# A recommender's attention and cross-product tower: what the first gathers wait for, and when the last tile's dense layers take their scores

## The chip, the cores and the metric

One NeuronCore of a Trainium2 chip runs the whole kernel. The metric is the device time of one execution in microseconds (us). TensorE (PE) multiplies matrices, VectorE (DVE), ScalarE (ACT) and GpSimd (POOL) do elementwise work, and SyncE (SP), ScalarE and GpSimd issue DMA loads. SBUF is the on-chip memory of 128 partitions; PSUM, eight banks of 512 f32 per partition, takes the results of TensorE. Engines run their own instruction streams and are ordered by semaphores alone.

## The reference

For 1024 samples, 50 features, embeddings of 300, 200 keys:

```python
e = stack([tbl_f[ids[:, f]] for f in range(50)], axis=1)      # (1024, 50, 300) gathered rows
def attn_pool(x, mask, w_a, b_a, w_b):                        # twice, with two sets of weights
    score = exp((x @ w_a + b_a) @ w_b)
    score = where(mask == 0, PAD, score)
    return einsum('bne,bn->be', x, softmax(score, axis=1)[..., 0])
h  = concatenate([q1, q2], axis=1) @ w5 + b5                  # (1024, 300)
f6 = h @ w6 + b6
cross = h[:, iu] * h[:, ju] * (v @ v.T)[iu, ju]               # 44850 pairs i < j
f7 = cross @ w7 + b7                                          # (1024, 300)
out8 = concatenate([f6, f7], axis=1) @ w8 + b8
z  = einsum('bu,bku->bk', out8, r_label_embedding)            # 200 key scores a sample
h  = concatenate([z, dense_ctx], axis=1)                      # 216 columns
h  = maximum(h @ W_top1 + b_top1, 0)                          # 512
h  = maximum(h @ W_top2 + b_top2, 0)                          # 256
y  = h @ W_top3                                               # (1024, 1)
```

## The kernel before

The batch is cut into 8 tiles of 128 samples, and each tile into two half tiles of 64 for the attention. A half tile's 50 x 64 gathered rows lie in `x` as 25 groups (`XT`) of 128 rows; each group is one indirect DMA, issued by GpSimd (line 640) with the addresses that it has added itself from `ids` and `offs` (line 633). `x` has two slots, so half tiles 0 and 1 are gathered without waiting for anything but the index loads. The 25 groups form six blocks (`BLOCK`), and each block has a semaphore `x_in` that counts its landed gathers. VectorE scores each group against the two attention vectors `wv` (line 680), ScalarE sums absolute values for the mask (line 871), and then `maxima`, `swap`, `exp_weights` and `spread` make the softmax weights, and TensorE pools the rows (lines 1142 and 1145).

At the start SP issues seven small loads that all count on `att_in` (lines 556 to 559: `ids`, `offs`, `w2rep`, `w1row`, `sel`, `mask`, `ident`), then the large `stage` (line 560), then `vi` and `vj` after the first block of gathers has landed, then weights after the sixth. GpSimd waits for all seven before its first address (line 627), TensorE waits for all seven before the product that makes `wv` (line 1127). ScalarE first copies `stage` to `pick` (line 1063), then `wv` out of PSUM (line 1065), and VectorE's scores wait for that.

The middle is the cross product: for each tile 355 steps (`KT`) in which TensorE spreads features into PSUM bank `ABANK` or the one behind it (line 1284), VectorE multiplies (line 786), and TensorE accumulates against `w7` (lines 1305 to 1316). `JOIN` says at which step a tile joins; four tiles run at once for most of the time. The order of every other piece is written out by `plan()`: it gives each unit of side work a step, and all engines walk the same steps in their own streams, bound only by semaphores. The side work is the attention of later half tiles, `tail`, `join` and `fin` units, the key scores (`DOTS`: which keys VectorE scores at which step, line 807), and the `top` units, the dense layers of a tile.

A tile's key scores go to `zc[:, t, 0:200]`, with the 16 dense columns loaded behind them, 216 in all. The label embeddings `le` come in chunks of 5 keys (`ZK`), with five buffers, and `zdone` counts finished chunks, 40 a tile. The four `top` units of a tile, all in PSUM bank `MISC`, are: transposing `zc` in two halves of 108 columns (line 1236) and copying both to `zT` (line 1008); `zT` times `wt1` (line 1246) and relu to `y1`; `y1` times `wt2` and relu to `y2` (line 1017); `y2` times `wt3` (line 1240), the copy to `yrow` (line 1013) and the output load by SP. The first of them waits for all 40 chunks of its tile. Each unit of TensorE waits for ScalarE's part of the unit before it (`ready`), in the order of `UNIT`. In `plan()` a tile's `top` units come one a step after its last key and not before step 1044, so those of tiles 0 to 6 follow each other at steps 1044 to 1071 and those of tile 7 at 1089 to 1092. An f32 product of this kernel is two matmul instructions in the profile.

Of the kernel before, what the change touches and what calls it, by code (L numbers as in the profile page):

```python
# [6 lines left out]
DENSE, HID1, HID2, RANK, ATT = 16, 512, 256, 4, 8  # L7
# [59 lines left out]
ZR = 5  # L67
Z_RATE = {4: 2.8, 3: 1.6, 2: 2.4, 1: 1.7, 0: 5.0}
TAIL, TOP = 5, 4

JOINS = [4] + [2] * (BT - 1)
LAST_IN = [j - 1 for j in JOINS]
# [196 lines left out]
def plan():  # L269
# [5 lines left out]
    def place(key, s):  # L275
        while s in taken or s in lefts:
            s += 1
        taken.add(s)
        at[key] = s
        return s  # L280
# [25 lines left out]
    while t < BT:  # L306
        a = len(fin)
        if a < BT and s >= END[a] + 1 and (a == 0 or s > fin[a - 1]) and (
                a == 0 or OUT_BANK[a] != OUT8 or s > zend.get(a - 1, s)):
            fin[a] = place(("fin", a, 0), s) + 2  # L310
        if t in fin and s > fin[t]:
            credit = min(credit + Z_RATE[len(active(s + AHEAD[4]))], 8.0)
            n = min(int(credit), KEYS - done)
            credit -= n
            if n:
                dots[s] = (t, done, done + n)
            done += n
            if done == KEYS:
                zend[t] = s
                b = max(s, NSTEP + 3) + 1  # L320
                for u in range(TOP):
                    b = place(("top", t, u), b) + 1
                t, done = t + 1, 0
        s += 1
    loops = max([s, *at.values()]) + 1
# [59 lines left out]
def build(nc, t_table, t_ids, t_offs, t_le, t_w7, t_vi, t_vj, t_att, t_w5, t_w6, t_w8,  # L385
# [6 lines left out]
    with ctx:  # L392
# [15 lines left out]
        def sem(name):  # L408
            return ctx.enter_context(nc.semaphore(name))
# [76 lines left out]
        assert ends["w6T"] <= ends["full"] and ends["w1row"] <= ends["bsel"] and ends["stage"] <= ends["wins"]  # L486
        ps = ctx.enter_context(nc.psum_tensor("ps", [P, 8, 512], f32))

        att_in = sem("att_in")
        stage_in = sem("stage_in")  # L490
        v_in = sem("v_in")
# [61 lines left out]

        @block.sync
        def _(sp):
            for dst, src in ((ids[:, :], t_ids), (offs[:, :], t_offs), (w2rep[:, :, :], t_att[:, :, 0:P]),
                             (w1row[:, :, :], t_att[:, :, P:P + XW]), (sel[:, :], t_sel), (mask[:, :, :], t_mask),
                             (ident[:, :], t_ident)):
                sp.dma_start(dst, src).then_inc(att_in, 16)
# [37 lines left out]
            for s in range(-LA - ahead, LOOPS):  # L597
                while n < len(PAIR_BEGIN) and PAIR_BEGIN[n] <= s + ahead:
                    load_w7(n)
                    n += 1  # L600
                if s == first_le:
                    sp.wait_ge(unit_ev, UNIT["tail", BT - 1, TAIL - 1] + 1)
                    sp.dma_start(wt1[:, :, :], t_wt1).then_inc(dense_in, 16)
                    sp.dma_start(wt2[:, :, :], t_wt2).then_inc(dense_in, 16)
                    sp.dma_start(zc[:, :, KEYS:], t_dense.rearrange("(t p) c -> p t c", p=P)).then_inc(dense_in, 16)
                while c < BT * ZT and s >= first_le and (c < ZR or CHUNK_AT[c - ZR] <= s):
                    load_le(c)
                    c += 1
                for t in range(BT):
                    if s == UNIT_AT["top", t, TOP - 1] + 1:  # L610
                        sp.wait_ge(unit_ev, UNIT["top", t, TOP - 1] + 1)
                        sp.dma_start(out[:, t * P:(t + 1) * P], yrow[:, t % 2, :]).then_inc(y_out[t % 2], 16)
            for t in range(BT):
                if UNIT_AT["top", t, TOP - 1] + 1 >= LOOPS:
                    sp.wait_ge(unit_ev, UNIT["top", t, TOP - 1] + 1)
                    sp.dma_start(out[:, t * P:(t + 1) * P], yrow[:, t % 2, :]).then_inc(y_out[t % 2], 16)
            for n in range(2):
                sp.wait_ge(y_out[n], BT // 2 * 16)

# [1 line left out]
        def _(pool):  # L621
# [2 lines left out]
            nc.gpsimd.memset(hs[:, :, :].bitcast(f32), 0.0).then_inc(init_done, 1)  # L624
            nc.gpsimd.memset(lone_at[:, :, :], LEAST).then_inc(init_done, 1)
            nc.gpsimd.memset(neg_at[:, :, :], LEAST).then_inc(init_done, 1)
            pool.wait_ge(att_in, 7 * 16)

            for n in range(2 * BT):
                slot = n % 2  # L630
# [37 lines left out]
        def _(dve):  # L668
# [144 lines left out]
            nc.vector.memset(qT[96:CH + 1, 0, :, :], 1.0).then_inc(init_done, 1)  # L813
            dve.wait_ge(wv_ready, 1)
            dve.wait_ge(init_done, 6)
            scores(0, range(ROWS_FIRST))
            dve.wait_ge(v_in, 32)
            nc.vector.tensor_tensor(vi, vi, vj, ALU.mult).then_inc(g_step, 1)
# [41 lines left out]
        def _(act):  # L860
# [143 lines left out]

            def top_unit(t, j):
                act.wait_ge(unit_mm, UNIT["top", t, j] + 1)
                if j == 0:
                    last = nc.scalar.activation(zT[:, :, :], ps[0:108, MISC, 0:2 * P]
                                                .rearrange("p (c b) -> p c b", c=2), ACT.Copy)
# [51 lines left out]

            act.wait_ge(stage_in, 16)
            nc.scalar.activation(pick[:, :], stage[:, :], ACT.Copy).then_inc(picked, 1)
            act.wait_ge(wv_mm, 1)
            nc.scalar.activation(wv[:, :, :], ps[:, 0:2, 0:XW], ACT.Copy).then_inc(wv_ready, 1)
            act.wait_ge(wv_ready, 1)
# [57 lines left out]

        @block.tensor
        def _(pe):
            pe.wait_ge(att_in, 7 * 16)
            for head in range(2):
                last = nc.tensor.matmul(ps[:, head, 0:XW], w2rep[:, head, :], w1row[:, head, :],
                                        start=True, stop=True)  # L1130
# [35 lines left out]
            def ready(u):  # L1166
                if u > 0:
                    pe.wait_ge(unit_ev, u)
# [48 lines left out]
            def finish_out8(t):  # L1217
# [9 lines left out]
                                            stop=(c == 2))  # L1227
                last.then_inc(out8_mm, 1)

            def top_unit(t, j):  # L1230
                ready(UNIT["top", t, j])
                if j == 0:
                    pe.wait_ge(zdone, (t + 1) * ZT)
                    pe.wait_ge(dense_in, 48)
# [193 lines left out]
```

## Time and profile before

| | us |
|---|---|
| median of three timed runs | 1947.3 (1946.55 to 1951.13) |
| the profiled execution's own time | 1951.67 |
| its span in the profile | 1949.8 |
| TensorE busy | 1748.4 (90%) |
| VectorE busy | 1637.5 (84%) |
| GpSimd busy | 1265.2 (65%) |
| ScalarE busy | 925.4 (47%) |

Mean granted TensorE clock 0.958. All times of the sections below are counted from the start of the span. Busy shares are means over the whole span; the stages at its two ends look different from its middle, and the rows below are taken mostly from these.

### The profile page before, as it was taken

How to read it: one execution, taken by the hardware profiler on the slowest of the kernel's cores; microseconds unless marked ns; L12 is line 12 of the kernel's file. 1: busy time of each engine (PE TensorE's matmuls, PEld its weight loads, DVE VectorE, ACT ScalarE, POOL GpSimd, SP SyncE). 2: the span in 40 equal slices, each digit the busy share in tenths (PEclk: the TensorE clock that was granted, in tenths of full speed). 3: DMA queues.
4: the chain of work that ended last, by engine and by line, in shares of the span. 5: the costliest groups of instructions: out<-in, count | busy, mean ns of one | idle time of the engine just before them, and what ended most of it. 6: DMA issues, size and time to landing. Idle time of an engine off the chain costs nothing.

```text
span 1949.8 us, 34825 instructions
## 1 busy us (share of the span) xinstructions
PE 1748.4 (90%) x10320; PEld 1465.5 (75%) x10320; DVE 1637.5 (84%) x6277; ACT 925.4 (47%) x2490; POOL 1265.2 (65%) x1111
## 2 busy tenths in 40 slices
PE   0487899899999999999999999999999999997762
PEld 0264566566666699999999999999999998665551
DVE  5568788787887348995599879979999999999897
ACT  3446657655675355555555555555555552000120
POOL 6755576665764188899799989998989993000000
PEclk9788899999999999999999999999999999999875
DMA  6666677675655248994389849877988889999996
GB/s 184 175 215 216 198 225 197 184 210 157 187 166 153 66 129 280 306 310 150 93 293 305 293 139 311 305 235 261 303 278 261 278 267 327 402 384 403 401 394 248
DMA packets 156088, 482.01 MB, mean 247 GB/s; under 512 B 22276, under 2 KB 34528, under 8 KB 155771
## 3 DMA queue, kind: packets, MB, share of 16 engines
q1 hardware_dynamic: 124392, 412.20, 61.5%
q0 software_dynamic: 19200, 61.47, 11.3%
q10 hardware_dynamic: 12306, 6.12, 1.1%
q8 instruction: 83, 1.36, 0.3%
q14 instruction: 107, 0.87, 0.1%
HBM read 478.16 MB, written 1.54 MB: 246 GB/s over the span
## 4 chain that ended last, share of the span: by engine, by line
PE 70%; DVE 14%; issue 6%; ACT 4%; DMA 4%; POOL 3%; SPq 0%; ACTq 0%; DVEq 0%
PE ps L1305 23%; PE ps L1316 17%; PE ps L1309 12%; PE ps L1284 8%; DVE le L807 6%; DVE full L786 3%; PE ps L1145 3%; POOL x L640 2%; DMA w<-in_w 2%; DVE junkv L680 2%; PE ps L1178 2%; PE ps L1246 2%; PE ps L1266 1%; DMA le<-in_le 1%; ACT pm L923 1%
## 5 line engine op out<-in xcount | busy, mean ns | idle before, releaser
L650 POOL TENSOR_TENSOR crossL<-full,crossH 128x512 fp32r<-128x512 f32 (+1 forms) x528 | 643.6, 1236 | 146.7 <-ACT crossH L1047 140.7
L807 DVE SCALAR_TENSOR_TENSOR le<-le,ps 128x300 f32<-128x300 f32 x1600 | 654.0, 464 | 3.7 <-DMA le<-in_le 3.7
L786 DVE SCALAR_TENSOR_TENSOR full<-ps,gate,wins 128x512 f32<-128x512 f32 (+3 forms) x924 | 497.9, 562 | 180.8 <-PE ps L1284 178.9
L1316 PE MATMUL ps<-w,full 128*128 128x300 f32 x1896 | 559.2, 430 | 20.9 <-DMA w<-in_w 20.6
L1305 PE MATMUL ps<-w7H,crossH 128*128 128x300 f32 x1892 | 538.1, 302 | 0.5 <-DVE w7L L795 0.5
L1305 PE MATMUL ps<-w7L,crossH 128*128 128x300 f32 x1892 | 533.8, 300 | 0.0
L1047 ACT ACTIVATE crossH<-full 128x512 fp32r<-128x512 f32 (+1 forms) x528 | 310.3, 588 | 420.2 <-DVE full L786 345.5
L640 POOL DMA_INDIRECT x<-in_table,idx x400 | 393.3, 983 | 121.4 <-issue 115.5
L1316 PEld LDWEIGHTS ps<-w,full 128*128 128x128 f32 x1896 | 349.1, 195 | 126.7 <-DMA w<-in_w 31.5
L1305 PEld LDWEIGHTS ps<-w7L,crossH 128*128 128x128 f32 x1892 | 356.6, 188 | 13.2
L1305 PEld LDWEIGHTS ps<-w7H,crossH 128*128 128x128 f32 x1892 | 356.0, 188 | 6.1 <-DVE w7L L795 3.0
L1284 PE MATMUL ps<-hT,pick 128*128 128x256 f32 (+3 forms) x1093 | 348.5, 367 | 13.2 <-DVE full L786 7.6
L680 DVE SCALAR_TENSOR_TENSOR junkv<-x,wv 128x300 f32<-128x300 f32 x800 | 331.1, 469 | 22.8 <-DMA x<-in_table,idx 22.7
L1309 PE MATMUL ps<-w7H,crossL 128*128 128x300 f32 x1892 | 346.5, 300 | 0.0
L1309 PEld LDWEIGHTS ps<-w7H,crossL 128*128 128x128 f32 x1892 | 287.5, 188 | 0.0
L1284 PEld LDWEIGHTS ps<-hT,pick 128*128 128x128 f32 x1093 | 193.4, 194 | 73.0 <-DVE full L786 25.9
L656 POOL TENSOR_TENSOR w7L<-w,w7H 128x600 fp32r<-128x600 f32 x158 | 235.1, 1488 | 0.0
L1038 ACT ACTIVATE bsel<-ps 128x512 f32<-128x512 f32 (+3 forms) x161 | 72.9, 453 | 278.0 <-PE ps L1266 253.9
L871 ACT ACTIVATE junka<-x 128x300 f32<-128x300 f32 x400 | 180.0, 450 | 32.8 <-DMA x<-in_table,idx 21.4
L1056 ACT ACTIVATE w7H<-w 128x600 fp32r<-128x600 f32 x265 | 182.9, 690 | 1.8 <-DMA w<-in_w 1.0
L807 DVE DVE_READ_ACCUMULATOR le<-le,ps 128x1 f32 x1600 | 138.6, 87 | 0.0
L795 DVE TENSOR_TENSOR w7L<-w,w7H 128x600 fp32r<-128x600 f32 x107 | 123.4, 1153 | 0.0
(99 smaller groups left out, 977.5 us busy)
## 6 DMA issues: line engine op xcount, KB each, us to landing
le<-in_le SPq DMA_DIRECT2D x320, 750.0 KB, 4.9
w<-in_w SPq DMA_DIRECT2D x521, 300.0 KB, 4.8
x<-in_table,idx POOLq DMA_INDIRECT x400, 3.6
wins<-rows_out ACTq DMA_DIRECT2D x7, 640.0 KB, 4.5
stage<-in_pick SPq DMA_DIRECT2D x1, 1502.0 KB, 6.4
w<-in_w SPq DMA_DIRECT2D x2, 703.1 KB
rows_out<-qT ACTq DMA_DIRECT2D x7, 150.0 KB
h<-in_vi SPq DMA_DIRECT2D x1, 710.0 KB, 5.1
```

The source lines that it names most:

```text
L640: nc.gpsimd.indirect_dma_start(out=x[:, slot, t, 0:EMB], out_offset=None, in_=t_table, in_offset=bass.IndirectOffsetOnAxis(ap=idx[:, slot, ...
L650: nc.gpsimd.tensor_tensor(crossL[:, p % NH, 0:n], full[:, ring(p, 0, len(active(p)))], crossH[:, p % NH, 0:n].bitcast(f32), ALU.subtract). ...
L656: nc.gpsimd.tensor_tensor(w7L[:, r % HS, :, :], w7[:, m % WS, :, :], w7H[:, r % HS, :, :].bitcast(f32), ALU.subtract).then_inc(low_w7_pool, 1)
L680: last = nc.vector.scalar_tensor_tensor(junkv[:, 2 * ((t + slot) % 2) + head, :], x[:, slot, t, 0:EMB], 1.0, wv[:, head, 0:EMB], ALU.mult, ...
L786: last = nc.vector.scalar_tensor_tensor(full[:, ring(p, n, w)].rearrange("p (t b) -> p t b", b=P), ps[:, ABANK + BUNCH_OF[p] % 2, shared(p ...
L807: last = nc.vector.scalar_tensor_tensor(le[:, c % ZR, k % ZK, :], le[:, c % ZR, k % ZK, :], 1.0, ps[:, OUT_BANK[t], 0:EMB], ALU.mult, ALU. ...
L1047: nc.scalar.activation(crossH[:, p % NH, 0:n], full[:, ring(p, 0, len(active(p)))], ACT.Copy).then_inc(high, 1)
L1056: nc.scalar.activation(w7H[:, r % HS, :, :], w7[:, m % WS, :, :], ACT.Copy).then_inc(high_w7, 1)
L1284: last = nc.tensor.matmul(ps[:, ABANK + BUNCH_OF[p] % 2, shared(p, n, w)] .rearrange("p (t b) -> p t b", b=P), lhs, hT2[:, at, c, :], star ...
L1305: nc.tensor.matmul(ps[:, ACC + SLOT[t], 0:EMB], crossH[:, s % NH, cols(n, 1)], w, start=(s == JOIN[t] and w is wh), stop=False)
L1309: last = nc.tensor.matmul(ps[:, ACC + SLOT[t], 0:EMB], crossL[:, s % NH, cols(n, 1)], wh, start=False, stop=(s == END[t] - 1))
L1316: last = nc.tensor.matmul(ps[:, ACC + SLOT[t], 0:EMB], full[:, ring(s, n, 1)], w7[:, m % WS, k, :], start=(s == JOIN[t]), stop=(s == END[t ...
```

## The change

Two edits. The first: `ids` and `offs` get a semaphore of their own, `ids_in`, and GpSimd waits for these two loads. The other five stay on `att_in`, so TensorE waits for five; VectorE and ScalarE get a wait for the five. The second: tile 7 has five `top` units. The first waits for 22 chunks (110 keys), transposes the first 108 columns into `ABANK`, and ScalarE copies them to `zT[:, 0]`. The second multiplies these with the first half of `wt1` into `MISC`, then waits for all chunks and transposes the second 108 columns into `ABANK`. The third adds the product with the second half of `wt1`. The rest is as it was. In `plan()` the first of them is placed after tile 6's last unit and after the step at which 110 keys are scored (step 1072), the others behind the last key.

```diff
+FIRST_KEYS = -(-108 // ZK) * ZK
@@ plan()
-                for u in range(TOP):
+                if t == BT - 1:
+
+                    b = max(b_, min(a for a in dots if dots[a][0] == t and dots[a][2] >= FIRST_KEYS) + 1)
+                    place(("top", t, 0), b)
+                    b = max(s, b) + 1
+                for u in range(t == BT - 1, TOP + (t == BT - 1)):
                     b = place(("top", t, u), b) + 1
+                b_ = b
@@ block.sync
-            for dst, src in ((ids[:, :], t_ids), (offs[:, :], t_offs), (w2rep[:, :, :], t_att[:, :, 0:P]),
+            for dst, src in ((ids[:, :], t_ids), (offs[:, :], t_offs)):
+                sp.dma_start(dst, src).then_inc(ids_in, 16)
+            for dst, src in ((w2rep[:, :, :], t_att[:, :, 0:P]),
...
-                    if s == UNIT_AT["top", t, TOP - 1] + 1:
+                    if t < BT - 1 and s == UNIT_AT["top", t, TOP - 1] + 1:
...
-            for t in range(BT):
-                if UNIT_AT["top", t, TOP - 1] + 1 >= LOOPS:
-                    sp.wait_ge(unit_ev, UNIT["top", t, TOP - 1] + 1)
-                    sp.dma_start(out[:, t * P:(t + 1) * P], yrow[:, t % 2, :]).then_inc(y_out[t % 2], 16)
+            t = BT - 1
+            sp.wait_ge(unit_ev, UNIT["top", t, TOP] + 1)
+            sp.dma_start(out[:, t * P:(t + 1) * P], yrow[:, t % 2, :]).then_inc(y_out[t % 2], 16)
@@ block.gpsimd
-            pool.wait_ge(att_in, 7 * 16)
+            pool.wait_ge(ids_in, 2 * 16)
@@ block.vector, before scores(0, ...)
+            dve.wait_ge(att_in, 5 * 16)
@@ block.scalar, top_unit
+                if t == BT - 1 and j < 2:
+                    nc.scalar.activation(zT[:, j, :], ps[0:108, ABANK, j * P:(j + 1) * P], ACT.Copy).then_inc(unit_ev, 1)
+                    return
+                j -= t == BT - 1
@@ block.scalar, between the copies to pick and wv
+            act.wait_ge(att_in, 5 * 16)
@@ block.tensor
-            pe.wait_ge(att_in, 7 * 16)
+            pe.wait_ge(att_in, 5 * 16)
...
+            def last_keys(j):
+
+                t = BT - 1
+                if j == 0:
+                    pe.wait_ge(product, NSTEP)
+                    pe.wait_ge(zdone, t * ZT + FIRST_KEYS // ZK)
+                    pe.wait_ge(dense_in, 48)
+                else:
+                    for m in range(HID1 // P):
+                        nc.tensor.matmul(ps[:, MISC, m * P:(m + 1) * P], wt1[:, 0, m * P:(m + 1) * P],
+                                         zT[:, 0, :], start=(m == 0), stop=False, skip_group_check=True)
+                    pe.wait_ge(zdone, (t + 1) * ZT)
+                nc.tensor.transpose(ps[0:108, ABANK, j * P:(j + 1) * P], zc[:, t, j * 108:(j + 1) * 108],
+                                    ident[:, :]).then_inc(unit_mm, 1)
@@ top_unit
+                if t == BT - 1 and j < 2:
+                    last_keys(j)
+                    return
+                j -= t == BT - 1
+                if t == BT - 1 and j == 1:
+                    for m in range(HID1 // P):
+                        last = nc.tensor.matmul(ps[:, MISC, m * P:(m + 1) * P], wt1[:, 1, m * P:(m + 1) * P],
+                                                zT[:, 1, :], start=False, stop=(m == HID1 // P - 1), skip_group_check=True)
+                    last.then_inc(unit_mm, 1)
+                    return
```

## Rows read from the trace of the kernel before

**Rows 1.** The page: busy us by engine, and the chain that ended last by engine.
```profile
PE 1748.4 (90%) x10320; PEld 1465.5 (75%) x10320; DVE 1637.5 (84%) x6277; ACT 925.4 (47%) x2490; POOL 1265.2 (65%) x1111
...
PE 70%; DVE 14%; issue 6%; ACT 4%; DMA 4%; POOL 3%; SPq 0%; ACTq 0%; DVEq 0%
```
**Rows 2.** Line 640, the gathers: ns min/median/max of an issue, and issue to landing.
```profile
L640 POOL DMA_INDIRECT x<-in_table,idx x400: 942/946/2098, 6.7 to 611.1; - x134
...
DMA to landing us min/median/max: 2.8/3.6/5.6
```
**Rows 3.** The chain that ended last, 0 to 130 us: start, us, what.
```profile
4.24 1.90 DMA ident<-in_ident
...
70.53 2.83 DMA x<-in_table,idx
...
95.51 6.38 PE ps L1178 x12
...
119.25 1.52 PE ps L1178 x6
```
**Rows 4.** Timeline, 0 to 15 us: start, us, what [idle before it <- its releaser].
```profile
0.75 0.40 SPq L559 DMA_DIRECT2D ids<-in_ids  x1
...
1.21 0.42 SPq L559 DMA_DIRECT2D offs<-in_offs  x1
...
6.20 0.24 POOL L633 TENSOR_TENSOR idx<-ids,offs 128x25 int32<-128x25 int32 x1 [4.61 <-DMA ident<-in_ident]
6.73 1.10 POOL L640 DMA_INDIRECT x<-in_table,idx  x1 [0.28 <-POOL idx L633]
...
11.13 2.71 ACT L1063 ACTIVATE pick<-stage 128x3004 fp32r<-128x3004 f32 x1 [9.09 <-DMA stage<-in_pick]
...
13.74 0.65 ACT L1065 ACTIVATE wv<-ps 128x602 f32<-128x602 f32 x1
...
14.87 0.47 DVE L680 SCALAR_TENSOR_TENSOR junkv<-x,wv 128x300 f32<-128x300 f32 x1 [13.74 <-DMA x<-in_table,idx]
```
**Rows 5.** Windows near the end: us, each engine's busy us, clock, DMA share, GB/s.
```profile
1910.00:1936.00 26.00, 0.00 (x0) 0.00 (x0) 26.00 (x135) 0.00 (x0) 0.00 (x0) 0.50 0.82 325
```
**Rows 6.** Timeline from the last key on.
```profile
1936.10 0.08 DVE L807 DVE_READ_ACCUMULATOR le<-le,ps 128x1 f32 x1
...
1936.29 0.64 PE L1236 MATMUL ps<-ident,zc 128*108 128x128 f32 x2 [31.29 <-issue]
1936.97 0.38 ACT L1008 ACTIVATE zT<-ps 108x256 f32<-108x256 f32 x1 [31.66 <-PE ps L1236]
...
1937.40 3.78 PE L1246 MATMUL ps<-zT,wt 108*128 108x128 f32 x16 [0.47 <-ACT zT L1008]
...
1948.26 0.26 SPq L616 DMA_DIRECT2D out_y<-yrow  x1
```
**Rows 7.** Windows of the first 11 us.
```profile
0.70:3.00 2.30, 0.00 (x0) 0.00 (x0) 0.27 (x1) 1.28 (x1) 0.85 (x5) 1.00 0.36 95
...
8.00:11.10 3.10, 0.55 (x2) 0.00 (x0) 0.00 (x0) 0.00 (x0) 2.36 (x3) 1.00 0.92 371
```
**Rows 8.** Timeline of VectorE: the scores that waited for a block of gathers.
```profile
22.58 0.47 DVE L680 SCALAR_TENSOR_TENSOR junkv<-x,wv 128x300 f32<-128x300 f32 x1 [3.54 <-DMA x<-in_table,idx]
...
35.17 0.47 DVE L680 SCALAR_TENSOR_TENSOR junkv<-x,wv 128x300 f32<-128x300 f32 x1 [1.94 <-DMA x<-in_table,idx]
```
**Rows 9.** Timeline of ScalarE: the end of tile 6's dense layers.
```profile
1905.04 0.27 ACT L1013 ACTIVATE yrow<-ps 1x128 f32<-1x128 f32 x1 [0.69 <-PE ps L1240]
```
**Rows 10.** Line 1246, the dense layers' products: ns min/median/max of one.
```profile
L1246 PE MATMUL ps<-y,wt x128: 274/275/582, 1842.7 to 1945.8; 128*128 128x128 f32 x128
```
**Rows 11.** A window of the prologue.
```profile
97.00:100.00 3.00, 3.00 (x7) 2.02 (x7) 0.00 (x0) 0.00 (x0) 2.17 (x3) 0.50 0.44 133
```
**Rows 12.** A window of the last stage of the cross product.
```profile
1745.00:1850.00 105.00, 80.13 (x336) 56.58 (x334) 95.43 (x463) 7.96 (x26) 0.00 (x0) 0.92 1.01 398
```
**Rows 13.** The chain that ended last, 1740 to 1850 us.
```profile
1788.12 7.95 DMA w<-in_w
```

More of the change, by code:

```diff
@@ L487, in build @@
         ps = ctx.enter_context(nc.psum_tensor("ps", [P, 8, 512], f32))
+        ids_in = sem("ids_in")
         att_in = sem("att_in")
```

## The prediction

> **What bounds the kernel now.** I read the busy shares and the chain that ended last first, because they say whether two small edits can matter at all. TensorE is busy 90% of a span of 1949.8 us and carries 70% of the chain [rows 1]. Neither edit touches TensorE's long middle part, so I read the two ends, where TensorE is idle: windows of the first 105 and the last 86 us, then the timelines inside them.
>
> At the start GpSimd issues the gathers. An issue takes 0.946 us in the median [rows 2], and fifty of them, for the first two half tiles, run from 6.73 us [rows 4] to the last at 70.53 [rows 3], 1.30 us from one to the next without a gap for anything else, and the chain follows them all the way: over the landing of `ident` at 4.24 + 1.90 = 6.14 us, through the gathers, to the landing of the fiftieth [rows 3]. The first gather waits for all seven loads of `att_in`, though it reads only `ids` and `offs`, issued at 0.75 and 1.21 us [rows 4].
>
> At the end VectorE scores keys without a pause (26.00 busy of 26.00 us, 135 instructions, two a key, so 0.385 us a key), and TensorE has no instruction there and a granted clock of 0.50 [rows 5]. After the last key the dense layers of tile 7 run as one chain of 1949.8 - 1936.2 = 13.6 us, no step beside another [rows 6].
>
> **The gather edit.** It removes five loads from POOL's wait. The window 0.70 to 3.00 moves 2.30 x 95 GB/s = 218 KB, which is `ids` and `offs` (200 and 12.5 KB of 1024 bytes) to the byte [rows 7]; so the bytes of both are in SBUF by 3.0, and what is left is their notice. `ident` needs 1.90 us from issue to notice [rows 3]; `offs` at the same rate is there at 1.21 + 1.90 = 3.11, and `ids`, larger but 0.46 earlier, at about the same time. I take 3.2, against 6.14: 2.9 us. From below: if the notice takes a gather's median of 3.6 us [rows 2], `ids` comes at 4.35 and 1.8 us are left. From above: notice at the last byte, 3.1 us.
>
> Does it reach the end? The gathers are bound by their issue, each following the one before, so all fifty move. But the DMA engines are not free at that moment: from 8.0 to 11.1 us, while the 1502 KB of `stage` come in, their share is 0.92 at 371 GB/s [rows 7]. Gathers 2.9 us earlier are 2.3 more of them (154 KB each) ahead of the end of `stage`: 0.36 MB at 371 GB/s, 1.0 us. `stage` then lands at 12.1 instead of 11.1, and behind its 2.71 us copy and the 0.65 us copy of `wv` on ScalarE VectorE's first score starts at up to 15.9 instead of 14.87 [rows 4]. That is covered: the second block of scores began at 22.58 only because its gathers had landed then, after 3.54 us of waiting [rows 8], and now lands at 19.7, while the ten instructions of the first block (4.1 us) end at 20.0. The 0.3 us is made up at the later blocks; the fifth alone waited 1.94 us [rows 8]. If the cover were gone, the price would be this 1.0 us, and the sum 3.9.
> The Trainium skill (Trainium Kernel Development and Optimization, § Key Constraints) has the rule behind this: loads issued from several engines run on the same 16 DMA engines and interleave, and a second issuer saves only issue time. The trace agrees, and here the issue time is what binds, so the sum by the rule is the same.
>
> The other waits. `vi` and `vj` are released by the first block's landing and move earlier by up to 2.9 us; they can delay the second block by some us, under the same idle time. VectorE and ScalarE get a wait for five `att_in` loads ahead of their first use of `wv`, and TensorE's falls from seven to five: `ident` is still the last of the five, and `wv` is ready at 14.4, behind `stage` [rows 4], so nothing queued behind these waits is later. SP issues the same loads in the same order. Behind the fiftieth gather everything is ordered by semaphores and nothing by absolute time: the weight loads are released by the landing of the sixth block, `w7` and `le` loads by TensorE, GpSimd and VectorE. I let 2.9 us pass through the remaining 1865 us unchanged.
>
> **The tail edit.** Tile 7's first unit now takes 108 scores. Its first 110 are done at 1936.2 - 90 x 0.385 = 1901.5, but tile 6's chain ends with its `yrow` copy at 1905.04 + 0.27 = 1905.31 [rows 9], so the unit starts then: one transpose, one copy, then four products into `MISC` (8 matmul instructions, since each f32 product is two) on an engine that is idle until 1936. SP's `le` loads and VectorE don't wait for them, and the last output load stood behind SP's loop before too. They take 2 to 3 us of an idle stretch of 31 us and cost nothing.
>
> After the last key there is one transpose instead of two, one copy of 108x128 instead of 108x256, and 8 matmuls instead of 16; from there on all is the same. Of the 16 in 3.78 us [rows 6] one lasts 0.582 at this clock, the longest of the line [rows 10] (16 at an even 0.236 would be the other reading), so a further one adds (3.78 - 0.58) / 15 = 0.213 us, and 8 fewer save 1.70, or 1.89 by the other reading. The transpose saves a third of its 0.64, 0.21, by the same pipelining; the copy of 256 columns took 0.38 [rows 6], one of 128 took 0.27 [rows 9]: 0.11. Together 2.0 us, at least the matmuls' 1.7, at most 1.89 + 0.32 + 0.11 = 2.3.
>
> **Sum.** 2.9 + 2.0 = 4.9 us. The profiled execution took 1951.67 us (1949.8 and 1.87 around it), which makes 1946.8 for one like it. It lies 4.4 us above the median of the three timed runs, 1947.3; from the median the forecast is 1942.4 us, 0.25% less. A measurement of this kernel tells about 0.3% (5.8 us) from no change, so the likeliest verdict is "within", if only just.
>
> **Rivals.**
> (a) The clock. In the prologue TensorE's granted clock moves between 0.5 and 1.0 (1.2 and 2.4 GHz): it is 0.50 in 97 to 100 us [rows 11], where twelve products took 6.38 us, while six like them took 1.52 at 119.25 [rows 3]; twelve cost 3.04 or 6.38. The same pieces now come 2.9 us earlier; if the rise falls on another piece, 3.3 us are won or lost: 1939.1 or 1945.7. For it: the three runs differ by 4.6 us with nothing changed. Against it: the idle stretch ahead, in which the clock fell, is as long as it was.
> The Trainium skill (TensorE: Matmul & The Clock Gate, § What's actually happening) says that the gate's watch runs free of the kernel's start, so the same work meets it at another phase each time; by that rule this is a scatter of every execution, and the median stays at 1942.4. No row of one execution can show that.
> (b) The gather gain is eaten: the late `wv`, or the weight loads around 45 to 60 us, hold the second half tile where it was. The tail alone is left: 1945.3. For it: one gather issue took 2.098 us instead of 0.946 [rows 2]. Against it: those loads are released by a gather's landing and move along.
> (c) The tail gain doesn't come, because TensorE's restart or a semaphore behind the last scores costs more than its matmuls: 1944.4. Against it: the gaps in [rows 6] are 0.04 to 0.05 us.
> (d) Slower. Between 1745 and 1850 us the DMA engines are full (share 1.01) [rows 12] and the chain waits for single loads; the one at 1788.12, 7.95 us [rows 13], is one of five such for `w7`, and two for `le` are as long. SP issues both kinds in one order, each behind a wait for its buffer. If 2.9 us change which load stands behind which, a sixth wait for `w7` can fall on the chain: 1947.3 - 4.9 + 8.0 = 1950.4. It decides from that sixth wait on. For it: a wait comes only in whole loads. Against it: all releases move together, and full DMA engines finish the same bytes in the same time.
>
> **How the numbers follow.** Forecast 0.62, (a) 0.14 (half each way), (b) 0.10, (c) 0.06, (d) 0.08. The bounds of the terms give 1.8 + 1.7 = 3.5 to 3.1 + 2.3 = 5.4 us, and the scatter of such a median adds 1 to 2 us: 1940.1 to 1945.3 for the forecast alone. The range takes in both ways of (a), (b) and (c): 1938.5 to 1947.3; (d) and the ends of the scatter lie outside. Faster by over 0.3% is below 1941.5: a third of the forecast's 0.62, the good half of (a), and a little scatter of the rest, 0.33 together. Slower by over 0.3% is above 1953.1, (d) with more than one load: 0.04. Within: 0.63.
>
> **What the profile after would show.** The `idx` addition at about 3.2 instead of 6.20 and the fiftieth gather at about 67.6; `pick` starting up to 1 us later; the first products of the long middle 3 us earlier; a transpose and eight matmuls in the idle stretch after 1900; and 11.6 instead of 13.6 us between the last key and the end. The prediction is wrong if the fiftieth gather has not moved, or moved and the scores behind it have not; if the tail after the last key is still over 13 us; or if the stretch between the fiftieth gather and the last key differs by more than 2 us from before, which would say that 1865 us of ordered work don't simply pass a shift on.

## The result

The kernel after took 1943.85 us in the median of 21 runs (1939.92 to 1949.73), the kernel before 1948.36 (1944.45 to 1954.22): a ratio of 0.9977, 95% interval 0.9968 to 0.9986. That is 0.23% or 4.5 us less, where 0.25% and 4.9 us were forecast. The profiled execution after took 1942.32 us with a span of 1940.3.

The first gathers. Timeline of the kernel after, 0 to 16 us: start, us, what, and in brackets the idle time before it and its releaser. It answers to [rows 4].

```profile
3.36 0.24 POOL L643 TENSOR_TENSOR idx<-ids,offs 128x25 int32<-128x25 int32 x1 [1.77 <-DMA offs<-in_offs]
3.88 1.10 POOL L650 DMA_INDIRECT x<-in_table,idx  x1 [0.28 <-POOL idx L643]
...
12.26 2.71 ACT L1078 ACTIVATE pick<-stage 128x3004 fp32r<-128x3004 f32 x1 [10.23 <-DMA stage<-in_pick]
...
13.26 0.33 SPq L573 DMA_DIRECT2D h<-in_vi  x1
...
15.56 0.47 DVE L690 SCALAR_TENSOR_TENSOR junkv<-x,wv 128x300 f32<-128x300 f32 x1 [14.44 <-ACT wv L1081]
```

The address addition starts at 3.36 us instead of 6.20. The cost shows too: `pick` starts 1.13 us later and VectorE's first score 0.69 us later. The second block of scores (VectorE's timeline, answering to [rows 8]) hides it:

```profile
20.40 0.55 DVE L690 SCALAR_TENSOR_TENSOR junkv<-x,wv 128x300 f32<-128x300 f32 x1 [0.69 <-DMA x<-in_table,idx]
```

VectorE is there 0.69 us before the gathers, so the late start costs nothing. The chain that ended last, 0 to 130 us of after, answers to [rows 3]:

```profile
1.20 2.08 DMA offs<-in_offs
...
67.31 2.84 DMA x<-in_table,idx
...
83.42 4.18 PE ps L1161 x48
...
90.80 3.31 PE ps L1194 x12
```

`offs` needs 2.08 us to its notice and is now the releaser; the fiftieth gather is issued 3.22 us earlier than at 70.53, 2.84 by the shorter wait and 0.4, by luck of the execution, by fewer slow issues. Then comes something that is not the change: the twelve products take 3.31 us where they took 6.38.

The tail. Timeline of TensorE and ScalarE after tile 6's last unit and after the last key, answering to [rows 6, 9]:

```profile
1902.34 0.32 PE L1258 MATMUL ps<-ident,zc 128*108 128x128 f32 x1 [0.36 <-ACT yrow L1028]
...
1903.03 1.16 PE L1255 MATMUL ps<-zT,wt 108*128 108x128 f32 x8 [0.37 <-ACT zT L1019]
...
1928.62 0.08 DVE L817 DVE_READ_ACCUMULATOR le<-le,ps 128x1 f32 x1
...
1928.76 0.46 PE L1258 MATMUL ps<-ident,zc 128*108 128x128 f32 x1 [24.57 <-DVE le L817]
1929.25 0.28 ACT L1019 ACTIVATE zT<-ps 108x128 f32<-108x128 f32 x1 [26.27 <-PE ps L1258]
...
1929.58 2.07 PE L1269 MATMUL ps<-zT,wt 108*128 108x128 f32 x8 [0.37 <-ACT zT L1019]
...
1932.88 3.79 PE L1287 MATMUL ps<-y,wt 128*128 128x128 f32 x16 [1.23 <-ACT y L1032]
```

The first half lies in idle time. Behind the last key eight matmuls take 2.07 us at half clock, which is 0.582 + 7 x 0.213; the copy takes 0.28 instead of 0.38 and the transpose 0.46 instead of 0.64. From the last key to the end of the span: 1940.3 - 1928.7 = 11.6 us, against 1949.8 - 1936.18 = 13.6.

The two spans differ by 9.5 us, twice what the change is worth. Milestones of the two executions split it; "f7(t)" is ScalarE's copy of tile t's finished cross product:

| point | before | after | after earlier by |
|---|---|---|---|
| fiftieth gather issued | 70.53 | 67.31 | 3.22 |
| half tile 1's exponentials | 77.25 | 74.04 | 3.21 |
| first `h` out of PSUM | 101.91 | 94.14 | 7.77 |
| f7(0) | 732.86 | 723.20 | 9.66 |
| f7(6) | 1748.09 | 1738.51 | 9.58 |
| last key | 1936.18 | 1928.70 | 7.48 |
| end of span | 1949.8 | 1940.3 | 9.5 |

The gather edit's 3.2 us arrive at 74 us. Between there and f7(0) the profile of after gains 6.4 us more, by TensorE's clock, as is shown below: 4.6 us by the first `h`, and 1.9 behind it, where before has a granted clock of 0.56 in 110 to 120 us with TensorE busy all the time, and after 1.00. From f7(0) to f7(6), over 1000 us, the lead stays within 0.1 us: ordered work does pass a shift on. The stage with full DMA engines then loses 2.1 us, with five waits for `w7` and two for `le` on the chain in both, of other lengths (7.04 to 8.86 us instead of 6.57 to 7.95 for `w7`). The tail gives 2.0.

### The profile page after: what moved, and what is told of

It reads as the page before. It is cut to its first block, busy times and chain, and to the rows that moved or that the text cites. A ratio compares the mean times of both kernels' runs of the same rounds, so it can differ in the third digit from the quotient of the medians.

```text
span 1940.3 us, 34829 instructions
## 1 busy us (share of the span) xinstructions
PE 1745.3 (90%) x10320; PEld 1465.5 (76%) x10320; DVE 1637.5 (84%) x6277; ACT 925.6 (48%) x2491; POOL 1264.8 (65%) x1111
## 3 DMA queue, kind: packets, MB, share of 16 engines
q0 software_dynamic: 19200, 61.47, 11.2%
## 4 chain that ended last, share of the span: by engine, by line
PE 64%; DVE 21%; issue 5%; DMA 4%; ACT 3%; POOL 3%; ACTq 0%; SPq 0%; DVEq 0%; POOLq 0%
PE ps L1346 21%; PE ps L1357 17%; DVE le L817 12%; PE ps L1350 10%; PE ps L1325 8%; DVE full L796 5%; PE ps L1161 3%; POOL x L650 2%; DVE junkv L690 2%; DMA w<-in_w 2%; PE ps L1194 2%; DMA le<-in_le 1%; PE ps L1307 1%; DVE w7L L805 1%; ACT pm L934 1%
## 5 line engine op out<-in xcount | busy, mean ns | idle before, releaser
L817 DVE DVE_READ_ACCUMULATOR le<-le,ps 128x1 f32 x1600 | 134.5, 84 | 0.0
L805 DVE TENSOR_TENSOR w7L<-w,w7H 128x600 fp32r<-128x600 f32 x107 | 123.3, 1152 | 0.0
```

The source lines that it names most:

```text
L817: last = nc.vector.scalar_tensor_tensor(le[:, c % ZR, k % ZK, :], le[:, c % ZR, k % ZK, :], 1.0, ps[:, OUT_BANK[t], 0:EMB], ALU.mult, ALU. ...
```

## The experiments

Every run was timed against the kernel before on its own chip, so ratios are to be compared and not times. All but `warm_tail2` had 7 to 12 runs. The columns of a window row are the stretch, its us, the busy us (instructions) of PE, PE's weight loads, DVE, ACT and POOL, then the granted TensorE clock as a share of 2.4 GHz, the DMA share and GB/s.

### Each edit alone

```diff
# gather_only: on the kernel before
-            for dst, src in ((ids[:, :], t_ids), (offs[:, :], t_offs), (w2rep[:, :, :], t_att[:, :, 0:P]),
+            for dst, src in ((ids[:, :], t_ids), (offs[:, :], t_offs)):
+                sp.dma_start(dst, src).then_inc(ids_in, 16)
+            for dst, src in ((w2rep[:, :, :], t_att[:, :, 0:P]),
-            pool.wait_ge(att_in, 7 * 16)
+            pool.wait_ge(ids_in, 2 * 16)
# and the waits for five; tail_only: the kernel after with these lines undone
```

> The index loads' own semaphore, without the tail edit. Theory of the forecast: the fiftieth gather is issued at about 67.5 us instead of 70.5, the wait in front of the first being shorter by 2.8 us, and this passes to the end: 2.8 us or 0.15% faster than the kernel before; the stretch from the last key to the end of the span stays 13.6 us. Rival (the gather gain is eaten by the late wv or by the weight loads): 0 us, with the scores behind the fiftieth gather where they were. A second rival, from the profile after the change: the shift also pulls TensorE's work of 83 to 107 us into full clock, as it did in that execution, always: then 7 to 8 us faster (0.4%).

> The split dense layers of tile 7, without the gather edit. Theory: 11.6 us instead of 13.6 from the last key to the end of the span in any execution, since the clock there is 0.50 either way, and 2.0 us or 0.10% faster than before by time; the first gather at 6.7 and the fiftieth at 70.5 us as before. Rival (the restart or the extra units cost as much as the 8 matmuls): no difference and over 13 us.

`gather_only`: 1946.31 us, ratio 0.9984 (0.9971 to 0.9997), that is 3.1 us less for 2.8 expected. `tail_only`: 1945.22 us, ratio 0.9975 (0.9963 to 0.9987), 4.9 us less for 2.0 expected, whose value of 0.9990 lies just outside the interval. In the profiles both do what was said: the fiftieth gather at 67.24 with a tail of 13.6 us, and at 70.26 with a tail of 11.2. The surplus of `tail_only` had no place in its own stretch, so both were run again on another chip.

> The tail edit alone once more, on another chip. The first time it came out 4.9 us below the kernel before (interval 2.5 to 7.2) where its own stretch shows 2.0 to 2.4. Theory (the rest was scatter: the clock's rise in the prologue and a VectorE subtraction that now and then waits 3 us for GpSimd near 790 us): 2.0 us or 0.10% below before, with an interval that holds 2.0. Rival (the split units give something more elsewhere): again 4 us or more.

> The gather edit alone once more, beside the run above. Theory: 2.8 us or 0.15% below the kernel before; with the tail's 2.0 the two add up to the 4.5 us of the whole change. Rival (the parts are not additive): 5 us or more, or 0 to 1 us.

`tail_again`: 1946.34 us, ratio 0.9983 (0.9971 to 0.9994). `gather_again`: 1946.17 us, ratio 0.9985 (0.9974 to 0.9997). The gather edit comes out at 3.1 and 2.9 us, close to its 2.8. The tail edit's second interval, 1.2 to 5.7 us, holds 2.0; the mean of its two, 4.1, is still above it. The trace assigns 2.0 to 2.4 us to the tail edit and no run showed a further effect, but time alone does not settle whether it is worth 2 or 4; the whole change less the gather edit leaves 4.5 - 3.0 = 1.5 us for it.

For the gather edit the profiles say more than the times, since f7(0) lies ahead of the middle's scatter. In the eight profiles that have the edit, no further wait and no added products in the prologue, f7(0) comes at 721.9 to 724.8 us; in the three without the edit it comes at 726.9, 727.7 and 732.9. The two groups don't overlap, and without the 732.9 of before their means are 4.1 us apart, for a shift of 2.8 to 3.2. So the shift reaches f7(0) whole in the mean.

### A larger dose ahead of the gathers

```diff
             pool.wait_ge(ids_in, 2 * 16)
+            pool.wait_ge(stage_in, 16)
```

> The kernel after, with GpSimd also waiting for the load of stage before its first addresses. Without gathers beside it stage lands at 10 to 11 us, so the first gather is issued at about 10.8 to 11.4 instead of 3.9 and the fiftieth about 7.2 us later than in the kernel after. Theory (a delay in front of the gathers passes to the end one for one): 7.2 - 4.9 = 2.3 us or 0.12% slower than the kernel before, 7 us slower than after. Rival (the prologue has slack that absorbs part of such a shift, and the middle more): under 4 us slower than after, so faster than before or equal.

1951.79 us, ratio 1.0009 (0.9996 to 1.0023): 1.8 us slower than before, where 2.3 was expected, and 6.2 us slower than the kernel after. Its fiftieth gather is issued at 75.43, 8.1 us behind after's 67.31, somewhat more than the 7.2 expected. With the uncertainty of both ratios (1.6 to 4.8 in a thousand, 3.1 to 9.4 us) a full passage of 8.1 us fits and one of under 3 does not; by time a passage of half can't be excluded. The profile excludes it as far as f7(0), which comes at 733.63 us, 8.8 to 11.8 later than in the eight profiles named above.

### wv before pick

```diff
-            act.wait_ge(stage_in, 16)
-            nc.scalar.activation(pick[:, :], stage[:, :], ACT.Copy).then_inc(picked, 1)
             act.wait_ge(att_in, 5 * 16)
             act.wait_ge(wv_mm, 1)
             nc.scalar.activation(wv[:, :, :], ps[:, 0:2, 0:XW], ACT.Copy).then_inc(wv_ready, 1)
             act.wait_ge(wv_ready, 1)
-            absolutes(0, range(XT))
+            absolutes(0, range(BLOCK[1]))
+            act.wait_ge(stage_in, 16)
+            nc.scalar.activation(pick[:, :], stage[:, :], ACT.Copy).then_inc(picked, 1)
+            absolutes(0, range(BLOCK[1], XT))
```

> The kernel after, with ScalarE copying wv out of PSUM and doing its first five rows before it waits for stage. Theory (the gathers' issue bounds the prologue, the start of the scores is covered): the first scores begin when the first block has landed, 2 to 4 us before 15.56, the fiftieth gather and the scores behind it stay, and the time is that of the kernel after: 0.23% faster than before. Rival (the 0.69 us late wv is on the path): another 0.7 us or more faster than after, with the fiftieth gather's block found waiting instead of awaited.

1942.78 us, ratio 0.9963 (0.9950 to 0.9977), an interval that overlaps after's. VectorE's timeline of this kernel:

```profile
13.37 0.47 DVE L690 SCALAR_TENSOR_TENSOR junkv<-x,wv 128x300 f32<-128x300 f32 x1 [12.23 <-DMA x<-in_table,idx]
...
20.62 0.47 DVE L690 SCALAR_TENSOR_TENSOR junkv<-x,wv 128x300 f32<-128x300 f32 x1 [3.12 <-DMA x<-in_table,idx]
```

The scores start 2.2 us earlier and then wait 3.12 us for the second block. From the fiftieth gather to half tile 1's exponentials 6.71 us pass, 6.73 in after. So the late `wv` was covered, and the time it was moved by bought only waiting. The two times can't tell this from the rival's 0.7 us; the rows do.

### The scatter: after once more, and TensorE kept busy in the prologue

```diff
# warm_start: after fold_weights() in the TensorE stream
+            def busy(n):
+                for _ in range(n):
+                    nc.tensor.matmul(ps[0:CH, ABANK + 1, 0:256], w6T[0:CH, 0, 0:CH], w8[0:CH, 0, 0:256], start=True, stop=True)
+            for t in range(15, XT):
+                pe.wait_ge(score_step, XT + t)
+                busy(1)
+            for a in (1, 3, 5, 7, 8, 10, 13):
+                pe.wait_ge(att_step, ATT_STEPS + a)
+                busy(1)
+            busy(1)
+            pe.wait_ge(ew_done, 2)
+            busy(1)
             pool_rows(1, range(ROUNDS))
```

> The kernel after, unchanged, on the chip of the two runs below, so that they have a comparison. 0.2 to 0.25% faster than the kernel before (4 to 5 us). Theory (the profiles of before and after differ by 9.5 us, 4.9 of it by the change and 4.6 by the place at which TensorE's clock rose in that execution): this profile's total is again within 3 us of 1944, whatever clock its 86 to 98 us show. Rival (the change itself moves the prologue into full clock): 8 us or more faster by time.

> The kernel after, with products that nobody reads (20 of 101x256 f32) on TensorE in its idle stretch of the prologue, each behind a step of the scores or of the softmax of half tile 1. Theory (the clock falls in that idle stretch, and its rise at a changing place makes the scatter of 4 to 5 us): the granted clock stays near 1.0 from 70 to 110 us, the 48 pooling matmuls take 2.9 us and the twelve products 3.0, and the time is 3 to 6 us (0.2 to 0.3%) below the kernel after, with a smaller spread of its runs. Rival (the prologue's clock doesn't matter for the end, or the extra work delays as much as it gives): the time of the kernel after within 1 us.

`after_again`: 1944.82 us, ratio 0.9973 (0.9959 to 0.9987), span 1943.4: total as expected, so the 9.5 us between the first two profiles is not all the change's. Where does the rest come from? First the windows from 86 to 104 us of the kernel before:

```profile
86.00:92.00 6.00, 6.00 (x50) 2.10 (x48) 0.00 (x0) 0.00 (x0) 4.48 (x6) 0.54 0.45 116
92.00:98.00 6.00, 3.79 (x15) 2.41 (x12) 0.17 (x1) 1.61 (x5) 4.48 (x6) 0.75 0.43 120
98.00:104.00 6.00, 4.22 (x11) 2.41 (x11) 0.51 (x1) 1.02 (x3) 4.56 (x6) 0.68 0.45 126
```

and the same of the kernel after:

```profile
86.00:92.00 6.00, 3.79 (x39) 2.00 (x28) 0.17 (x1) 1.61 (x5) 4.48 (x6) 1.00 0.48 128
92.00:98.00 6.00, 3.42 (x17) 2.22 (x15) 0.47 (x1) 1.68 (x5) 4.60 (x5) 1.00 0.48 128
98.00:104.00 6.00, 4.66 (x22) 4.24 (x22) 2.25 (x8) 2.25 (x6) 4.67 (x6) 0.58 0.44 114
```

These windows don't begin and end with the pieces, so here are the 48 pooling matmuls and the twelve products by themselves, in before:

```profile
86.64:92.31 5.67, 5.61 (x48) 2.02 (x48) 0.00 (x0) 0.00 (x0) 4.42 (x5) 0.57 0.49 131
95.50:101.90 6.40, 6.37 (x12) 3.88 (x12) 0.00 (x0) 0.00 (x0) 4.88 (x6) 0.51 0.45 124
```

and in after:

```profile
83.42:87.60 4.18, 4.13 (x49) 1.57 (x48) 0.00 (x0) 0.00 (x0) 3.27 (x4) 0.77 0.50 126
90.80:94.10 3.30, 3.30 (x12) 2.20 (x12) 0.00 (x0) 0.00 (x0) 2.66 (x3) 1.00 0.52 135
```

In before the granted clock is 0.57 for the first and 0.51 for the second, in after 0.77 and 1.00. From half tile 1's exponentials to the first `h` this makes 24.7 us against 20.1; all the other profiles of kernels without added products in the prologue, whether with the gather edit or without it, have 20.0 to 21.4, and the twelve products take 3.3 us in every profile but that of before. The kernel before was profiled in an unlucky execution.

The Trainium skill (TensorE: Matmul & The Clock Gate, § What's actually happening) has the gate's watch run free of the kernel's start, which is the scatter of rival (a). The traces agree in that one kernel gets other clocks in another execution: the 48 pooling matmuls, behind the same idle stretch, took 4.18 us in after and 4.78 in `after_again`, 4.85 and 4.08 in the two profiles of the gather edit, 5.08 and 4.61 in those of the tail edit.

`warm_start`: 1942.66 us, ratio 0.9967 (0.9952 to 0.9982), 1.2 us below `after_again` and within the noise of both, where 3 to 6 were expected. Its seven runs spread over 6.7 us, the nine of `after_again` over 5.7. Its windows of 70 to 104 us say where the gain went:

```profile
70.00:80.00 10.00, 7.70 (x26) 3.15 (x25) 6.29 (x36) 6.08 (x26) 7.56 (x9) 1.00 0.46 125
80.00:86.00 6.00, 4.52 (x53) 2.01 (x52) 1.16 (x2) 1.10 (x6) 4.77 (x5) 1.00 0.47 124
86.00:92.00 6.00, 3.79 (x24) 2.46 (x17) 0.17 (x1) 1.61 (x5) 4.49 (x5) 1.00 0.44 118
92.00:98.00 6.00, 3.07 (x12) 1.97 (x10) 0.47 (x1) 2.03 (x6) 4.48 (x6) 0.71 0.43 121
98.00:104.00 6.00, 5.01 (x22) 4.59 (x23) 2.29 (x9) 1.89 (x5) 4.52 (x6) 0.50 0.46 124
```

The clock is 1.0 from 60 to 92 us, and the exponentials to `h` take 18.6 us. But it falls to 0.71 and 0.50 in 92 to 104 us, where the pieces are short and wait for each other, so part of the half clock has only moved to another place. The expectation missed here, and the theory that this stretch makes the scatter of the times is not shown.

### TensorE kept busy behind the last scores

```diff
# warm_tail1, ahead of the wait for the last chunk of scores
+                    for k in range(FIRST_KEYS // ZK + 1, ZT):
+                        pe.wait_ge(zdone, t * ZT + k)
+                        nc.tensor.matmul(ps[:, ABANK + 1, :].rearrange("p (a b) -> p a b", b=HID2), ident[:, :],
+                                         wt2[:, 0:2, :], start=True, stop=True)
# warm_tail2: the matmul stands in a loop
+                        for _ in range(2 if k < ZT - 1 else 1):
```

> The kernel after, with one product of 128x512 f32 that nobody reads on TensorE behind each chunk of five keys of the last 18, in the idle stretch before the last key. Theory (the dense layers behind the last key run at half clock only because TensorE was idle): the granted clock from 1905 on is above 0.5, the 8 matmuls behind the last key take 1.1 us instead of 2.07, the 16 take 2.05 instead of 3.79, and 8.2 to 8.6 us instead of 11.6 lie between the last key and the end; 3 us or 0.16% below after. Rival (at a busy share of under half at full clock the clock doesn't stay): 0.5 granted for much of it, and 11.6 us as before, or more, where a product delays the last transpose by up to 1 us.

> As the run before, but two such products behind each chunk and one behind the last but one. Theory: the clock stays at 1.0 surely, and the tail is 8.2 to 8.6 us. Rival: at half clock two of them take longer than a chunk's 1.94 us, TensorE falls behind by up to 1.4 us a chunk, the last transpose waits for them, and the end comes 5 us or more later than in the kernel after.

`warm_tail1`: 1943.99 us, ratio 0.9969 (0.9957 to 0.9981). The granted clock in steps of 5 us from 1910 us was 1.00, 0.80, 0.86 and 1.00, and 0.66 in 1930 to 1935 us, when it mattered; 10.8 us from the last key to the end, between the two expectations. `warm_tail2` (one run, 1944.03 us, so its total says little): TensorE is busy all the time from 1905 to 1930 us, at a granted clock of 1.00, and waits for the last key with 0.81 us to spare. Its timeline behind the last key:

```profile
1933.63 0.32 PE L1263 MATMUL ps<-ident,zc 128*108 128x128 f32 x1 [0.81 <-DVE le L817]
1934.31 1.16 PE L1274 MATMUL ps<-zT,wt 108*128 108x128 f32 x8 [0.37 <-ACT zT L1019]
1936.70 2.05 PE L1292 MATMUL ps<-y,wt 128*128 128x128 f32 x16 [1.23 <-ACT y L1032]
1939.47 0.60 PE L1286 MATMUL ps<-y,wt 128*1 128x128 f32 x4 [0.71 <-ACT y L1032]
```

8.4 us from the last key to the end of the span instead of 11.6: the tail's half clock comes from TensorE's 25 idle us before it, and 3.2 us of it came back, in this execution, through work that nobody reads.

### All together

```diff
# all_three: wv_first, warm_tail2 and warm_start, and in the TensorE stream behind it
+            busy(2)
             for j in range(H_UNITS):
                 tail_unit(0, j)
+                busy(1 if j < 2 else 4)
             pe.wait_ge(picked, 1)
             for j in range(FIRST_JOINS):
                 join_unit(0, j)
+                busy(j == 0)
```

> The kernel after with wv copied first, with unread products on TensorE in the idle stretches of the prologue (now up to 105 us) and two behind each of the last 18 chunks. Theory: granted clock near 1.0 from 70 to 107 us, 8.4 us from the last key to the end instead of 11.6 (3.2 us), and 1.5 to 4 us less in the prologue; together 5 to 7 us below the kernel after, 0.5 to 0.6% below the kernel before. Rival (the prologue's clock gain is lost again behind 107 us, as in the run with products up to 85 us only): 3.2 to 4 us below after, 0.4% below before, all from the tail.

1941.23 us, ratio 0.9960 (0.9944 to 0.9976): 0.40% below before, where 0.5 to 0.6 was expected and 0.4 by the rival. It is the lowest ratio of all kernels here, though its interval overlaps that of after. Its tail was 10.5 us, not 8.4:

```profile
1932.66 3.48 PE L1293 MATMUL ps<-y,wt 128*128 128x128 f32 x16 [1.23 <-ACT y L1032]
```

The clock was 1.00 up to the last key and 0.79 from 1931 to 1934.5 us, in the dense layers themselves. The same pieces behind the same busy stretch ran at 1.00 to the end in the profile of `warm_tail2`, with 2.05 us for these sixteen, so filling the idle stretch does not make sure of the clock. In the prologue the clock was 0.50 at 66 to 70 us already, 0.67 in 70 to 80 and 0.67 in 98 to 104. The ratios put this kernel 3.3 us below after; its profile shows 1.1 of them in the tail, and for the rest no place is shown.

### The second scatter: a VectorE subtraction that waits for GpSimd

`after_again` lost 3.6 us against after between f7(0) and f7(1), all of it at one place. Timelines of VectorE, GpSimd and TensorE there:

```profile
788.70 5.05 POOL L660 TENSOR_TENSOR crossL<-full,crossH 128x512 fp32r<-128x512 f32 x4
...
791.36 4.44 DVE L805 TENSOR_TENSOR w7L<-w,w7H 128x600 fp32r<-128x600 f32 x1
...
793.72 1.44 POOL L666 TENSOR_TENSOR w7L<-w,w7H 128x600 fp32r<-128x600 f32 x1
...
795.86 0.40 PE L1346 MATMUL ps<-w7H,crossH 128*128 128x300 f32 x1 [1.79 <-DVE w7L L805]
```

In after the same one took less than half:

```profile
789.74 1.79 DVE L805 TENSOR_TENSOR w7L<-w,w7H 128x600 fp32r<-128x600 f32 x1
```

The median of 107 is 1.09, the shortest 0.77. Here it lasts until 0.64 us after GpSimd's own unbroken row of subtractions ends (795.16), and TensorE waits for it, 1.79 us. The rest of the 3.6 us is TensorE's clock again, which falls behind this wait; in after the same window has 1.00:

```profile
796.00:800.00 4.00, 4.00 (x19) 3.91 (x20) 4.00 (x17) 2.02 (x4) 1.48 (x2) 0.61 0.26 52
```

The 0.64 us is no accident. In the 14 profiles, `half_pool` included, 327 of VectorE's `w7L` subtractions take 1.5 us or more, and every one of them ends 0.64 or 0.65 us after the end of a GpSimd subtraction. That is how it looks when VectorE can begin its work only once GpSimd's instruction is done. The 1.79 us of after ends behind the first end of a GpSimd instruction, the 4.44 us behind the third: VectorE was passed over twice. Of 13 profiles, half_pool below left out, eight have at least one such subtraction of 4.3 to 4.5 us, in six of them at 789 to 800 us and in two near 892 (two of the six have a second one at 1121), and all of them end behind the third end of a GpSimd instruction; the profiles of before, after, `gather_only`, `tail_only` and `wv_first` have none.

> The kernel after, with half of the w7L subtractions on GpSimd in all stretches instead of two of three where four tiles run. Theory (VectorE's subtraction of 4.3 to 4.5 us is one that waits until GpSimd has no subtraction of its own to follow at once; GpSimd is busy over 18 of 20 us there): GpSimd gets gaps, no subtraction of VectorE takes over 2.2 us, the stretch between the first two out8 sums shows no 3.6 us more, and the scatter shrinks; the median is 0 to 2 us below the kernel after unless VectorE, which fills its time with key scores, becomes the bound. Rival (the long one has nothing to do with GpSimd's load): one of over 4 us again with a chance of two in three; or VectorE's added work makes it 3 us or more slower than after.

```diff
-    return r % (3 if len(active(PAIR_BEGIN[SPLIT_PAIRS[r]])) == NS else 2) != 0
+    return r % 2 != 0
```

1955.73 us, ratio 1.0041 (1.0027 to 1.0055). The longest of 133 subtractions on VectorE is 1.84 us, so with gaps on GpSimd (16.62 busy of 20 us instead of 18.59 in 1020 to 1040) the long ones are gone in this profile, though waits for the end of one GpSimd instruction stay. But VectorE, full in both, does 26 more of them: 145.5 us instead of 123.3, and the stretch from f7(0) to f7(1) is 2.8 us longer than in after, the three behind it 3.1, 3.5 and 3.7 (184.33, 175.67 and 142.28 us against 181.27, 172.18 and 138.60). One execution without the long one is no proof that more gaps prevent it, as five of thirteen had none; the cost is beyond doubt: 8 us against before, some 12 against after. The rival's second half came true.

The Trainium skill (SBUF — State Buffer, § Who interferes with whom) says that a VectorE `tensor_tensor` with both inputs in SBUF contends with GpSimd's reads, and that the one that comes second is blocked for the whole of the other's instruction. The trace agrees, with its 0.64 us behind a GpSimd instruction in all 327, and adds that the blocked one can stay so over three instructions in a row. What decides whether VectorE gets in at the first end or the third is open; `half_pool` does not settle it.

## Why the prediction was right, point by point

- The landing of `ids` and `offs`: 3.2 was taken, 1.20 + 2.08 = 3.28 was measured. The gain of the wait, 2.9 forecast, was 2.84.
- The cost of the earlier gathers, 1.0 us for `stage`: 1.13. The cover was there: VectorE waited 0.69 us at the second block, and `wv_first` showed that a start 2.2 us earlier is worth nothing.
- The passage to the end, one for one: f7(0) came 4.1 us earlier in the mean of the profiles with the edit, from f7(0) to f7(6) the lead changed by 0.08 us, and `gather_only` and `gather_again` found 3.1 and 2.9 us in the time.
- The tail: 2.0 forecast, 2.02 by the two profiles, down to the 0.213 us of one more matmul. Tails of the split form were 11.0 to 11.6 us in kernels without added products ahead of the last key, and the old form 13.6 in three of three. The time found 4.9 and 3.3 us in two measurements, so here the profiles carry the point and not the time.
- Rival (a) was the right kind of rival with a wrong size. It was priced at 3.3 us from one group of twelve products, which differed by 6.38 - 3.31 = 3.1. All of the half clock up to 120 us was worth some 6.4 us between the first two profiles. As a rival for the median it didn't come. The kernel before had its profile in such an execution, and the forecast didn't suffer, since it started from the median of the three timed runs, 4.4 us below that profile. That median, 1947.3, was itself 1.1 us below the 1948.4 of 21 runs, which is most of what lies between the forecast of 1942.4 and the measured 1943.85.
- The step that missed stands in the last part: a stretch between the fiftieth gather and the last key that differs by more than 2 us was to prove the theory of passage wrong. It differed by 7.48 - 3.22 = 4.3 us, and against before by 3.8 in `tail_only` and 7.3 in `gather_only`. The theory holds and the test was bad: it compared single executions, in which a stretch scatters by up to 6.4 us of clock in the prologue, 3.6 us of the blocked subtraction and the clock behind it, and 2 us of late `w7` loads. Only the shift between two milestones with no such piece between them can test it.
- Rivals (b) and (c): (b) is spoken against by `gather_only`, whose interval reaches from 0.6 to 5.7 us, and by f7(0), which comes earlier in all profiles with the edit, (c) by the tail's 11.6 us.
- Rival (d) had a wrong price. The kernel after has no sixth wait for `w7` on its chain between 1740 and 1850 us, but others have: `gather_again` six, `tail_only` seven, `wv_first` eight. From f7(6) to the last key it takes 187.8, 187.8 and 188.6 us there, against 188.1 in before and 190.2 in after with five each. So one more wait on the chain costs nothing like 8 us; "full DMA engines finish the same bytes in the same time", the argument against (d), is what the profiles show, within 3 us.

## What to carry to other kernels

A wait that stands first in a stream whose issue rate bounds a stage was worth its full length here, as the work behind it had slack, and the sign of it is the releaser's name in the timeline: `ident`, which the instruction doesn't read. Where a last chain follows a long reduction, split it by the part of its input that is complete early; its price is then read from rows at the clock that the idle engine will have, and the later matmuls cost their interval (0.213 us), not their duration (0.582).

Before a difference of two profiles is explained, compare milestones of both, and look at a second execution: here half of the 9.5 us was scatter. Milestones of several profiles, ahead of the stretches that scatter, can tell what the times of a dozen runs leave open.

## What the runs showed of the hardware

- With unread matmuls that kept TensorE busy without a pause the granted clock was 1.00 (1905 to 1930 us in `warm_tail2`); with one such matmul behind each chunk of keys it moved between 0.80 and 1.00 (`warm_tail1`). In chains of short pieces that wait for ScalarE it was 0.66 (`warm_tail1`, 1930 to 1935 us), 0.50 (`warm_start`, 98 to 104 us) and in one profile 1.00 (`warm_tail2`, 1933.5 to 1942 us).
- Executions of one kernel get other clocks: the same 48 matmuls took 4.18 and 4.78 us in the two profiles of the kernel after.
- A VectorE subtraction of two SBUF operands, 1.09 us in the median, took 4.44 us beside an unbroken row of GpSimd subtractions, and TensorE then waited 1.79 us for it. All 327 that took 1.5 us or more ended 0.64 or 0.65 us after the end of a GpSimd subtraction.
